# A gate stage with its second scale moved forward and two groups of expert weights loaded in it

### What is the reference?

```python
# block 1, its end: out_cat [4, 2048, 512] comes from the scans
y = einsum('btd,cd->btc', out_cat, out_w)
x = x + layernorm(y)
# block 2: 32 experts
xn = layernorm(x)
logits = einsum('bsd,ed->bse', xn, gate_w) + gate_b
probs = softmax(logits, axis=-2)                  # over the tokens
vals, idx = top_k(probs per expert, 8)            # 8 tokens for each expert
merged = einsum('bked,bke->bed', xn[idx], vals)   # one row for each expert and batch
h = gelu([merged, 1] @ w1[e])                     # w1: [32, 257, 1024]
o = [h, 1] @ w2[e]                                # w2: [32, 1025, 256]
out = zeros.at[idx].add(o * vals)
x = x + layernorm(out)
```

### What was edited?

DVE writes the normalised tile of group g ahead of the first statistics of group g+1 instead of behind them. The tiles and semaphores of the expert weights (128 KB a partition) are opened ahead of the gate's stage and closed behind the expert stage. The sixteen 1 MB transfers of the first two groups of weights are issued by SyncE in the gate's stage, one a group, between the loads for group g+2 and the store of group g, with no wait of their own. The expert stage issues them no more.

```diff
@@ phase_gate, SyncE
                 if g + 2 < NGR:
                     load_a(g + 2)
                     load_x(g + 2)
+                ahead(sp, g)
                 store(g)
                 if g > 0:
                     store_normed(g - 1)
@@ phase_gate, DVE
             for g in range(NGR):
                 add(g)
                 stats_x(g)
+                normed(g)
                 if g + 1 < NGR:
                     stats_a(g + 1)
-                normed(g)
@@ phase_experts
-        W1 = [m.sb(f"W1{u}", [P, 4, CC, HID]) for u in range(2)]
-        W2 = [m.sb(f"W2{u}", [P, 4, HC, D]) for u in range(2)]
...
-        w1_ld, w2_ld = ([m.sem(f"{n}{u}") for u in range(2)] for n in ("w1_ld", "w2_ld"))
...
-            for g in range(2):
-                load(g)
             sp.wait_ge(w_done, 1)
             sp.dma_start(w_d.rearrange("b e t -> (b e) t"), LG[:, :]).then_inc(w_st, 16)
             for g in range(2, EG):
@@ sandwich
+        with ExitStack() as ctx:
+            m = Mem(nc, ctx, "first")
+            HID = d["w1"].shape[2]
+            W1 = [m.sb(f"W1{u}", [P, 4, CC, HID]) for u in range(2)]
+            W2 = [m.sb(f"W2{u}", [P, 4, HID // P, D]) for u in range(2)]
+            w1_ld, w2_ld = ([m.sem(f"{n}{u}") for u in range(2)] for n in ("w1_ld", "w2_ld"))
+            w1_v, w2_v = expert_weights(d["w1"], d["w2"])
+
+            def ahead(sp, i):
+
+                u, piece = divmod(i, 8)
+                k = piece % 4
+                if piece < 4:
+                    sp.dma_start(W1[u][:, k, :, :], w1_v[u][:, k]).then_inc(w1_ld[u], 16)
+                else:
+                    sp.dma_start(W2[u][:, k, :, :], w2_v[u][:, k]).then_inc(w2_ld[u], 16)
+
+            phase_gate(nc, ycat, d["out_w"], d["x"], x1, xn2, ident, d["gate_w"], d["gate_b"], logits, ahead)
+            phase_experts(nc, logits, xn2, d["w1"], d["w2"], d["pick"], ident, routed, expert_out,
+                          W1, W2, w1_ld, w2_ld)
```

More of the change, by code:

```diff
@@ L1098, with phase_gate @@
 HEADS2, DH2 = 8, 32
-def phase_gate(nc, y_d, ow_d, x_d, xnew_d, xn_d, ident_d, gw_d, gb_d, lg_d):
+def phase_gate(nc, y_d, ow_d, x_d, xnew_d, xn_d, ident_d, gw_d, gb_d, lg_d, ahead):
     E4 = T // GT
@@ L1996, in _, with expert_weights, phase_experts @@
                 rope(g, 3)
-def phase_experts(nc, lg_d, xn_d, w1_d, w2_d, pick_d, ident_d, w_d, o_d):
+def expert_weights(w1_d, w2_d):
+    return (w1_d[:, 0:D, :].rearrange("(g k) (c p) n -> g p k c n", k=4, p=P),
+            w2_d[:, 0:w2_d.shape[1] - 1, :].rearrange("(g k) (c p) n -> g p k c n", k=4, p=P))
+def phase_experts(nc, lg_d, xn_d, w1_d, w2_d, pick_d, ident_d, w_d, o_d, W1, W2, w1_ld, w2_ld):
     HID = 1024
@@ L2037, in phase_experts @@
                                "t_put", "t_got", "o_put", "o_got", "o_st"))
-        w1_ld, w2_ld = ([m.sem(f"{n}{u}") for u in range(2)] for n in ("w1_ld", "w2_ld"))
         x_ld = [m.sem(f"x_ld{u}") for u in range(NX)]
         xb_v = xn_d.rearrange("(b q p h i) d -> q h p b i d", b=B, p=P, h=J // 2, i=2)
-        w1_v = w1_d[:, 0:D, :].rearrange("(g k) (c p) n -> g p k c n", k=4, p=P)
-        w2_v = w2_d[:, 0:HID, :].rearrange("(g k) (c p) n -> g p k c n", k=4, p=P)
+        w1_v, w2_v = expert_weights(w1_d, w2_d)
         block = ctx.enter_context(nc.Block())
@@ L2399, in sandwich @@
         phase_wkv(nc, xnT, d["rkv_w"], d["decay"], d["first"], ident, ycat)
-        phase_gate(nc, ycat, d["out_w"], d["x"], x1, xn2, ident, d["gate_w"], d["gate_b"], logits)
-        phase_experts(nc, logits, xn2, d["w1"], d["w2"], d["pick"], ident, routed, expert_out)
+        with ExitStack() as ctx:
[15 more added lines that the diff above has]
+                          W1, W2, w1_ld, w2_ld)
         phase_rope(nc, routed, expert_out, x1, x2, ident, d["wqkv1"], d["rope"], qk1, v1)
```

### What does the profiler show before the change?

The page is one execution under the profiler, slowest core; times in us unless marked ns, Lnnn a source line. Parts: engine busy times, 40 slices in busy tenths (PEclk is TensorE's granted clock), DMA queues, the critical chain, the costliest instruction groups (busy, mean ns, idle before and its releaser), DMA issues. The chain is left out here.

```text
span 5167.2 us, 90410 instructions
## 1 busy us (share of the span) xinstructions
PE 4714.2 (91%) x34043; PEld 2087.8 (40%) x34043; DVE 4237.2 (82%) x5517; ACT 3452.0 (67%) x6176; POOL 1334.3 (26%) x881
## 2 busy tenths in 40 slices
PE   6999785697899999999999999999998879999993
PEld 3444451364333333333333333333334445555532
DVE  6999651297999999999999999999993877777736
ACT  4777210032588888888888888888886326666663
POOL 2333220165000000000000000000001219999992
PEclk9999896898799999999999999999998659999996
DMA  5110469788334333334333334333322941232305
GB/s 184 50 53 37 148 209 384 261 286 236 50 53 54 52 48 48 48 53 54 52 48 48 48 52 55 52 48 48 48 34 76 312 128 42 67 73 66 76 12 166
DMA packets 390773, 498.42 MB, mean 96 GB/s; under 512 B 165440, under 2 KB 278880, under 8 KB 373312
## 3 DMA queue, kind: packets, MB, share of 16 engines
q1 hardware_dynamic: 372928, 467.47, 38.5%
q10 hardware_dynamic: 17408, 25.17, 1.3%
HBM read 325.15 MB, written 165.02 MB: 95 GB/s over the span
## 5 line engine op out<-in xcount | busy, mean ns | idle before, releaser
L776 DVE TENSOR_REDUCE at_NM<-at_MX 128x1 f32<-128x1024 f32 (+1 forms) x3008 | 3085.5, 1051 | 304.2 <-PE at_MX L608 276.2
L718 ACT ACTIVATE at_PB<-at_S 128x512 f32<-128x512 f32 x5056 | 2719.9, 597 | 582.8 <-PE at_S L637 450.8
L608 PE MATMUL at_MX<-at_KT,at_QT 48*128 48x512 f32 (+1 forms) x5056 | 1917.7, 455 | 67.0 <-DMA at_VS<-v 52.3
L637 PE MATMUL at_S<-at_QT,at_KT 50*128 50x512 f32 (+1 forms) x5056 | 1897.3, 441 | 6.1 <-ACT at_PB L718 5.8
L649 PE MATMUL at_AV<-at_PB,at_VS 128*32 128x256 f32 (+1 forms) x18304 | 1566.6, 414 | 16.5 <-ACT at_AVS L726 15.6
L637 PEld LDWEIGHTS at_S<-at_QT,at_KT 50*128 50x128 f32 (+1 forms) x5056 | 800.7, 187 | 877.3 <-ACT at_PB L718 771.8
L608 PEld LDWEIGHTS at_MX<-at_KT,at_QT 48*128 48x128 f32 (+1 forms) x5056 | 790.4, 190 | 318.3 <-DVE at_NM L776 213.7
L649 PEld LDWEIGHTS at_AV<-at_PB,at_VS 128*32 128x32 f32 x18304 | 363.3, 108 | 857.8 <-ACT at_PB L718 748.5
L542 POOL CAST at_NMR<-at_NMF 16x128 fp32r<-16x128 f32 x79 | 22.1, 279 | 1630.7 <-ACT at_NMF L731 1630.7
L569 POOL TENSOR_TENSOR at_SUM<-at_SUM,at_PB 128x2048 f32<-128x2048 f32 x90 | 415.2, 4613 | 10.9
L916 PE MATMUL wkv_PQ<-wkv_XT,wkv_WT 128*128 128x512 f32 x768 | 339.7, 599 | 42.2 <-DVE wkv_DL L1036 25.4
(11 more groups left out here) (209 smaller groups left out, 3545.0 us busy)
## 6 DMA issues: line engine op xcount, KB each, us to landing
moe_W<-in_w SPq DMA_DIRECT2D x64, 1024.0 KB, 12.0
at_QT<-qk SPq DMA_DIRECT2D x408, 128.0 KB, 5.0
at_KT<-qk SPq DMA_DIRECT2D x384, 128.0 KB, 6.7
qk<-r_HI SPq DMA_DIRECT2D x52, 512.0 KB, 4.8
qk<-r_LO SPq DMA_DIRECT2D x52, 512.0 KB, 5.5
at_VS<-v SPq DMA_DIRECT2D x96, 256.0 KB, 8.9
at_KT<-qk SPq DMA_DIRECT2D x96, 256.0 KB, 6.2
ycat<-wkv_Y SPq DMA_DIRECT2D x32, 512.0 KB, 2.6
```

Source lines behind the costliest of these rows:

```text
L608: ins = nc.tensor.matmul(MX[r][:, a, :], q_of(s)[h:h + NQ, b * P:(b + 1) * P], k_of(it, s, b * P // W)[h:h + NQ, (c + a) * W:(c + a + 1) * W],
L637: nc.tensor.matmul(SP_[item(it, s, "score", t)[1]][:, :], k_of(it, s, c)[h:h + NQ + 2, kb * P:(kb + 1) * P], q_of(s)[h:h + NQ + 2, c * W:( ...
L718: nc.scalar.activation(PB[:, t % NPB, :], SP_[r][:, :], ACT.Exp, scale=scale).then_inc(exp_done, 1)
L776: nc.vector.tensor_reduce(NM4[:, b, c:c + 1], MX[r][:, :, :].rearrange("p a n -> p (a n)"), AX_X, ALU.max, negate=True).then_inc(ring_got, 1)
```

### How long did it take before?

| | before |
|---|---|
| median of 3 runs | 5173.67 us |
| profiled execution | 5168.98 us |
| its span | 5167.2 us, TensorE's mean granted clock 0.942 |
| PE busy | 4714.2 us (91%) |
| DVE busy | 4237.2 us (82%) |
| ACT busy | 3452.0 us (67%) |
| POOL busy | 1334.3 us (26%) |
| moved by DMA | 498.42 MB, mean 96 GB/s |

### What was predicted before the run?

The prediction took TensorE to set the gate's pace, with the queue limiting the gain, and token transfers to hold the expert stage's head: 5173.7 - 14 - 17 + 1 = 5143.7 us, predicted 5144, range 5132 to 5155.

### Did it help?

The kernel needs nearly the same time, 0.33% less.

The changed kernel takes 5158.72 us (median of 8 runs, 5153.41 to 5159.69) against 5173.86 us (8 runs, 5170.23 to 5181.56): a ratio of 0.9967, 95% interval 0.9957 to 0.9976. That is 15 us faster, half of the 30 us forecast and outside the range of 5132 to 5155 us.

What follows compares the result with a forecast made beforehand.

Steps and rivals of the forecast that it cites:

- The gate's stage: Gate's stage: TensorE's 1.36 us idle goes, period 11.20 to 9.84 us; queue at 334 GB/s holds it at 10.3; gain 14 us.
- The token sums: Head of expert stage: without competing weights, five pairs of token tiles end near 819 instead of 836.23, 17 us sooner.
- All that follows them shifts: Expert stage after the token sums: third group's weights start 17 us sooner, and everything behind them moves as much earlier.
- The barrier: One more barrier in the changed kernel, claimed to cost about 1 us.
- The strongest way to slower: Gate's stage: queue saturates, source tiles late, period 13.5 us, 35 us lost against 17 won, about 5192 us; slower 0.02.

### Why was the prediction wrong?

The main cause of the measured outcome: the change saves 15.2 us in the gate's stage and 14.8 us in the head of the expert stage, 30 us where 31 were forecast, and gives 9.8 us of it back in the rest of the expert stage. Of these, 6.9 us are lost because the weight tiles, opened earlier, now start 128 B past a multiple of 256 B and land more slowly; the other 2.9 us are lost in the last group of experts, where TensorE ran at its lower clock for longer, and what caused that stays open.

**The gate's stage, forecast 14 us, measured 15.2.** The forecast said that TensorE would no longer wait for the normalised tile, that this would take the period from 11.20 us to 9.84 us at best, and that the queue would hold it at 10.3 us. The first part held; the queue did not hold it, as the period fell to 9.77 us in most groups. That the sum came out close is partly luck: fourteen intervals gained 19.1 us, and the end of the stage, which the forecast had left out, gave back 2.9 us ahead of the last transposes, which wait for DVE's chain, and 1.1 us behind them. With DVE's new order alone, and the weights loaded in the expert stage as before, the stage was 18.3 us shorter; so the sixteen added transfers cost 3.2 us there. The queue, for which 334 GB/s had been read off a stretch that was not full, moved 350 GB/s in the same stage.

**The token sums, forecast 17 us, measured 14.8.** The mechanism was as described: without the weights beside them the token tiles come sooner, and the third group's weights are issued sooner. Five pairs of tiles took 21 us from the first issue to the copy of the sum, not 18, each released by its transfer.

**"All that follows them shifts" is the step that failed.** It took for granted that six groups of weights would need as long as before, as the same transfers in the same order. They needed 126.4 us instead of 119.5 from the third group's issue to the last group's first product, a group 22.2 us instead of 20.8, with the queues over 90% busy in both. With 128 B of unused space ahead of the weight tiles, and the change otherwise whole, a group took 20.85 us and the stretch 119.3 us again; the kernel took 5150.4 us, inside the forecast's range, though this time is weaker evidence than the pace, as the stages that no change touches were 7.7 us shorter in its profiled execution than in that of the change alone. With the same 128 B put into the kernel before, and nothing else, a group took 22.2 us, the stretch 126.4 us, and the kernel was slower by a ratio of 1.0021 (1.0011 to 1.0030). The place of the tiles alone sets the pace, whatever the order of loads and waits. The diff showed that the tiles were opened at another point; the forecast counted their transfers and did not ask where they would lie.

The other 2.9 us lie between the last group's first product and the last result copy. That took 18.5 us in the kernel before, where TensorE was granted 0.92 of its full clock of 2.4 GHz on the mean, and 21.4 to 21.5 us at 0.79 in the profiled executions of all five other kernels, also of those whose tiles start on a multiple of 256 B. The forecast took the clock in this stretch to stay as it was, without saying so; no run shows why it fell.

The Trainium skill, page "DMA: Bandwidth & Descriptors", section "How a descriptor splits into AXI transactions", says that the first transaction of a descriptor that does not start on a 256 B boundary begins at the boundary below, and that the bytes ahead of the start are fetched unused and still cost beats. By it a run of 1 KB that starts 128 B past a boundary has 36 beats of 32 B instead of 32, one of 4 KB 132 instead of 128: an estimate of 12.5% and 3% more. The sizes in the traces are close: 385 to 349 GB/s is 10% more time on runs of 1 KB, 421 to 408 GB/s 3% on runs of 4 KB. Here it is the place written to in SBUF that lies off the boundary, while the source in HBM is the same; that these beats are the mechanism is inferred from the sizes and not shown.

**The barrier, forecast 1 us, measured 1.2.** The hand-over from the last result copy to the next stage's first matmul went from 12.9 to 14.1 us. In the two other kernels with one more barrier it was 13.5 and 13.7 us, in the two others without it 12.7 and 12.8.

**The rest.** The forecast's 30 us are 14 + 17 - 1; the stages in the traces give 15.2 + 14.8 - 9.8 - 1.2 = 19 us, and the medians 15. What lies between is in stages that the change leaves alone, whose length differs from execution to execution: from the first attention's first load to the end it was 3899.5 us in the profiled execution before, 3904.8 after, and 3897.1 to 3912.3 over six of them. No run here assigns those 4 us to the change.

**The strongest way to slower did not happen.** It had the queue saturate in the gate's stage and the source tiles come late. The queue was saturated (over 90% busy in nearly every slice), and the source tiles landed after 10.0 us instead of 5.5, but they are issued some 12.4 us ahead of their use, so only two of the intervals before the last grew, from 9.77 to about 10.2 us. The full queue told more on the stores: in five of the last six groups DVE sat idle for 2.06 to 2.40 us, instead of 1.46, until the store of the normalised tile two groups back had landed. So DVE came late to the last group, whose interval was 9.57 us, where it was 7.99 with DVE's new order alone.

### What carries over to other kernels?

When a change moves a tile that transfers write, look where it now starts: in a stage whose queues are full, a start 128 B off the 256 B grid made every group 1.4 us (7%) longer, most on the short runs, and 128 B of unused space undid it. In the kernel before, as built, the first tile of every stage starts at byte 17024, off that grid as well; no run here moved those. Work that was taken off a full queue was worth only what lay ahead of the first wait behind it: sixteen transfers, 42 us at the 402 GB/s of the full queue, gained 14.8 us, since the later loads wait for the first product. And before one engine's wait for another is taken out, compare the other's chain with the new period. Here DVE's 9.6 us a group just fit under TensorE's 9.77, so that waits for stores on the full queue carried through to the last group.

### What did the runs show of the hardware?

The rate at which a transfer from HBM lands in SBUF depended on whether its tile started on a multiple of 256 B or 128 B past one, the only two places tried. Packets off the grid took 5 ns more whatever their size: 51 ns instead of 46 for runs of 1 KB, 164 instead of 159 for runs of 4 KB (medians), and the queues moved 349 GB/s instead of 385 and 408 instead of 421. In the three kernels with the weight tiles off the grid a group took 22.2 us, in the three with the tiles on it 20.8 to 20.9 us.
